# Decoder layer on eight cores: where the second row's context values and last key tile are made, and which slots four weights use

### Which function is being tuned?

```python
# x (16,112,512), ctx (16,375,512), all float32; 16 heads of 32
x = x + attn(layernorm(x))                       # self-attention, low-rank heads
hs = layernorm(x)
q = hs @ Wq.T + bq ; k = ctx @ Wk.T + bk ; v = ctx @ Wv.T + bv
p = softmax(clip(where(mask, q k / sqrt(32), -1e4), -50, 50))
delta = layernorm(rs * ((p v) @ Wo.T + bo)) * gamma + beta
x = x + delta                                    # cross-attention
h = layernorm(x)
x = x + fwht(silu(h @ W1.T) * (h @ W3.T)) @ W2.T # FFN, hidden 2048
```

### What does the change do?

Row 1's value tiles move from ahead of the query projection into the cross-attention, between the steps of row 0 and those of row 1. Row 1's last key tile moves from the fifth unit of self-attention to behind the turning of x. Row 0's value tiles move one unit up. Row 1's output projection moves behind the first `up_rows`, and the turning of its x behind the last. The weights xq, f1, f2, f3 and f4 (and those that reuse their slots) have other slots, with other conditions for refilling; VectorE's and ScalarE's programs follow. No matmul is added or dropped.

```diff
-        "wo": 3, "xq": 4, "xo": 0,
-        "f0": 3, "f1": 1, "f2": 5, "f3": 4, "f4": 2, "f5": 0, ...
+        "wo": 3, "xq": 2, "xo": 0,
+        "f0": 3, "f1": 4, "f2": 1, "f3": 5, "f4": 2, "f5": 0, ...
 # slot_free
-  "xq": ck_ready 8, "f1": cv_ready 6, "f2": cv_ready 6, "f3": cq_ready KC, "f4": x1_done 1
+  "xq": v_ready 2,  "f1": ck_ready 8, "f2": cv_ready 6, "f3": cv_ready 6,  "f4": cq_ready KC
 # TensorE
-                if u < 5:
+                if u < 4:
...
+                elif u == 4:
+                    split_ready("xv")
+                    pe.wait_ge(s["ck_done"], 6)
+                    context_values(0, 0, bank[5])
                 elif u == 5:
                     fold_outputs(0)
...
-            context_values(0, 2, bank[5], range(1, KC))
+            context_values(0, 2, bank[4], (1,))
             pe.wait_ge(s["x1_done"], 1)
-            self_output(1, bank[4])
-            pe.wait_ge(s["cv_done"], 3)
-            context_values(1, 0, bank[5])
-            pe.wait_ge(s["x1_done"], 2)
-            context_values(1, 1, bank[4])
+            self_output(1, bank[5])
+            context_values(0, 2, bank[4], (2, 3))
             for j in range(NB):
                 transpose_x(1, j, bank[6 + j])
-            pe.wait_ge(s["cv_done"], 4)
-            context_values(1, 2, bank[5])
+            pe.wait_ge(s["cv_done"], 3)
+            context_keys(1, 3, bank[4])
             split_ready("xq")
...
-            for s_ in range(NB * KT):
-                cross_scores(s_)
-                if s_:
-                    cross_attend(s_ - 1)
-                if s_ == KT + 1:
-                    cross_output(0)
-            cross_attend(NB * KT - 1)
+            cross_scores(0)
+            cross_scores(1)
+            cross_attend(0)
+            cross_scores(2)
+            cross_attend(1)
+            context_values(1, 0, bank[6])
+            cross_attend(2)
+            context_values(1, 1, bank[7])
+            cross_scores(3)
+            pe.wait_ge(s["cv_done"], 4)
+            context_values(1, 2, bank[6])
+            cross_output(0)
+            cross_scores(4)
+            pe.wait_ge(s["cv_done"], 6)
+            cross_attend(3)
+            cross_scores(5)
+            cross_attend(4)
+            cross_attend(5)
             transpose_x(2, 0, out_bank(0, 1))
-            cross_output(1)
             for c in range(TS):
                 up_rows(0, c)
-                if c == TS - 2:
+                if c == 0:
+                    cross_output(1)
+                if c == TS - 1:
                     transpose_x(2, 1, out_bank(1, 1))
 # VectorE
-            context_values(2, bank[5])
-            add_self(1, bank[4])
+            statistics(1, (0,))
+            add_self(1, bank[5])
             dve.wait_ge(s["x1_done"], 2)
-            statistics(1, range(NB))
+            statistics(1, (1,))
+            context_values(2, bank[4])
+            apply(1, range(NB), 3)
             split_lo("xo", (0,))
-            apply(1, range(NB), 3)
...
+            cross_out(0, 0)
+            cross_out(0, 1)
             cross_out_lo(0)
+            context_values(4, bank[7])
+            clip(3)
+            context_values(5, bank[6])
+            split_lo("f2", (0,))
             delta_statistics(0)
-            clip(KT + 2)
             delta_gamma(0)
+            clip(4)
             add_delta(0)
             statistics(2, (0,))
-            cross_out(1)
+            clip(5)
             apply(2, (0,), 4)
+            cross_out(1, 0)
             x_lo(2, 0, out_bank(0, 1))
+            cross_out(1, 1)
             cross_out_lo(1)
+            rows_hidden(0)
```

More of the change, by code:

```diff
@@ L64 @@
 GROUP_AFTER = {("up", 13): 0}
-CROSS_SPLITS = {0: ("f1", (0,)), 1: ("f1", (1,)), 2: ("f2", (0,)), 4: ("f2", (1,))}
-SLOT = {"wk": 0, "wq": 1, "wv": 2, "ctx0": 0, "xk": 4, "ctx1": 1, "xv": 5, "wo": 3, "xq": 4, "xo": 0,
-        "f0": 3, "f1": 1, "f2": 5, "f3": 4, "f4": 2, "f5": 0, "g0": 3, "g1": 1, "f6": 5, "f7": 4, "g2": 2, "g3": 0}
+SLOT = {"wk": 0, "wq": 1, "wv": 2, "ctx0": 0, "xk": 4, "ctx1": 1, "xv": 5, "wo": 3, "xq": 2, "xo": 0,
+        "f0": 3, "f1": 4, "f2": 1, "f3": 5, "f4": 2, "f5": 0, "g0": 3, "g1": 4, "f6": 1, "f7": 5, "g2": 2, "g3": 0}
 SPLITS = list(SLOT)
@@ L236, in slot_free @@
             for sem_name, value in {
-                    "ctx0": (("k_ready", 2),), "ctx1": (("q_ready", 2),), "xq": (("ck_ready", 8),), "xo": (("cv_ready", 3),),
-                    "f0": (("y1_ready", 2),), "f1": (("cv_ready", 6),), "f2": (("cv_ready", 6),), "f3": (("cq_ready", KC),),
-                    "f4": (("x1_done", 1),), "f5": (("y2_ready", 2),), "g0": (("rows_ready", TS + 1),), "g1": (("rows_ready", TS + 2),),
+                    "ctx0": (("k_ready", 2),), "ctx1": (("q_ready", 2),), "xq": (("v_ready", 2),), "xo": (("cv_ready", 3),),
+                    "f0": (("y1_ready", 2),), "f1": (("ck_ready", 8),), "f2": (("cv_ready", 6),), "f3": (("cv_ready", 6),),
+                    "f4": (("cq_ready", KC),), "f5": (("y2_ready", 2),), "g0": (("rows_ready", TS + 1),), "g1": (("rows_ready", TS + 2),),
                     "f6": (("rows_ready", TS + 3),), "f7": (("rows_ready", TS + 4),), "g2": (("up_ready", 2),), "g3": (("up_ready", 4),),
@@ L439, in rows, with context_keys @@
                 return last
-            def context_keys(n, mt):
-                w, ctx, out = weight("xk"), context(n), bank[4 + mt % 2]
+            def context_keys(n, mt, out=None):
+                w, ctx, out = weight("xk"), context(n), out or bank[4 + mt % 2]
                 for c in range(KC):
@@ L634, in _ @@
                     context_keys((u + 3) // KC, (u + 3) % KC)
+                elif u == 4:
+                    split_ready("xv")
+                    pe.wait_ge(s["ck_done"], 6)
+                    context_values(0, 0, bank[5])
                 elif u == 5:
                     fold_outputs(0)
-                    split_ready("xv")
                     pe.wait_ge(s["ck_done"], 7)
[L639 to L643, removed]
+                    context_values(0, 1, bank[4])
+                elif u == 7:
                     split_ready("wo")
                     pe.wait_ge(s["cv_done"], 1)
-                    self_output(0, bank[4])
+                    self_output(0, bank[5])
                 attend(u)
@@ L650, in _ @@
             pe.wait_ge(s["cv_done"], 2)
-            context_values(0, 2, bank[5], (0,))
+            context_values(0, 2, bank[4], (0,))
             fold_outputs(1)
-            context_values(0, 2, bank[5], range(1, KC))
+            context_values(0, 2, bank[4], (1,))
             pe.wait_ge(s["x1_done"], 1)
-            self_output(1, bank[4])
-            pe.wait_ge(s["cv_done"], 3)
-            context_values(1, 0, bank[5])
-            pe.wait_ge(s["x1_done"], 2)
-            context_values(1, 1, bank[4])
+            self_output(1, bank[5])
+            context_values(0, 2, bank[4], (2, 3))
             for j in range(NB):
                 transpose_x(1, j, bank[6 + j])
-            pe.wait_ge(s["cv_done"], 4)
-            context_values(1, 2, bank[5])
+            pe.wait_ge(s["cv_done"], 3)
+            context_keys(1, 3, bank[4])
             split_ready("xq")
@@ L667, in _ @@
             for mt in range(KC):
-                if mt < 2:
-                    pe.wait_ge(s["cv_done"], mt + 5)
+                if mt == 0:
+                    pe.wait_ge(s["ck_done"], 8)
                 project("xq", (mt,), bank[QUERY_BANK[mt]], "cq_ready")
@@ L673, in _ @@
             pe.wait_ge(s["q2_done"], KC)
-            for s_ in range(NB * KT):
-                cross_scores(s_)
-                if s_:
-                    cross_attend(s_ - 1)
-                if s_ == KT + 1:
-                    split_ready("xo")
-                    pe.wait_ge(s["bo_in"], 16)
-                    cross_output(0)
-            cross_attend(NB * KT - 1)
+            cross_scores(0)
[9 more added lines that the diff above has]
+            context_values(1, 2, bank[6])
+            split_ready("xo")
+            pe.wait_ge(s["bo_in"], 16)
+            cross_output(0)
[5 more added lines that the diff above has]
+            cross_attend(5)
             transpose_x(2, 0, out_bank(0, 1))
-            cross_output(1)
             pe.wait_ge(s["cexp_done"], HQ * NB * KT)
@@ L731, in diagonal_hi, with context_keys @@
                     last.then_inc(s[done], 1)
-            def context_keys(i):
+            def context_keys(i, src=None):
                 n, mt = i // KC, i % KC
                 act.wait_ge(s["ck_ready"], i + 1)
-                act.activation(k2[:, n, mt], bank[4 + mt % 2][:, 0:SE], ACT.Identity, bias=bk[:, mt:mt + 1]).then_inc(s["ck_done"], 1)
+                act.activation(k2[:, n, mt], (src or bank[4 + mt % 2])[:, 0:SE], ACT.Identity, bias=bk[:, mt:mt + 1]).then_inc(s["ck_done"], 1)
             def cross_query(mt):
@@ L848, in _ @@
                     exp(u + 2)
+                if u + 2 < NB * KC - 1:
                     context_keys(u + 2)
```

(62 more changed lines are left out.)

### What does the profiler show before the change?

One profiled execution on the slowest core, in us unless ns is written; L12 is line 12 of the kernel. 1 busy time (PEld: TensorE's weight loads), 2 busy tenths in 40 slices (PEclk: granted clock), 3 DMA queues, 4 the chain that ended last, 5 costly groups with the idle time before them and its releaser, 6 DMA issues. The chain is left out here.

```text
span 235.2 us, 4100 instructions; the slowest of 8 cores (232.4 to 235.2 us)
## 1 busy us (share of the span) xinstructions
PE 195.2 (83%) x1648; PEld 166.6 (71%) x1648; DVE 152.3 (65%) x233; ACT 109.0 (46%) x246; POOL 76.5 (33%) x60
## 2 busy tenths in 40 slices
PE   0159999999999999799893599699949919859993
PEld 0149978988776787699573289699949918647772
DVE  3896895636324689165949648734496899799502
ACT  2255865899853414467241434245547312650300
POOL 3910000222410057012013217268944499044000
PEclk9999999999999999959979689999988985979999
DMA  5997946064512222522200220685325550000002
GB/s 156 247 220 265 208 108 181 3 217 143 151 31 89 89 89 92 178 89 95 92 4 0 92 89 1 115 231 105 98 86 176 178 180 3 0 0 0 3 0 78
DMA packets 8841, 24.58 MB, mean 105 GB/s; under 512 B 1880, under 2 KB 2136, under 8 KB 8822
## 3 DMA queue, kind: packets, MB, share of 16 engines
q1 hardware_dynamic: 8822, 24.32, 35.3%
HBM read 23.85 MB, written 0.46 MB: 103 GB/s over the span
## 5 line engine op out<-in xcount | busy, mean ns | idle before, releaser
L905 DVE TENSOR_TENSOR slot_lo<-raw,slot_hi 128x1024 fp32r<-128x1024 f32 (+1 forms) x28 | 38.7, 1393 | 5.9 <-ACT slot_hi L717 5.9
L717 ACT ACTIVATE slot_hi<-raw 128x1024 fp32r<-128x1024 f32 (+1 forms) x36 | 36.7, 1048 | 9.6 <-DMA raw<-in_wk 5.6
L97 PE MATMUL bank<-xt_hi,slot_hi 128*128 128x224 f32 x112 | 34.0, 303 | 1.8 <-DVE xt_lo L924 1.3
L98 PE MATMUL bank<-xt_lo,slot_hi 128*128 128x224 f32 x112 | 33.5, 299 | 0.0
L99 PE MATMUL bank<-xt_hi,slot_lo 128*128 128x224 f32 x112 | 33.2, 297 | 0.0
L97 PE MATMUL bank<-slot_hi,xt_hi 128*112 128x256 f32 (+1 forms) x88 | 29.0, 329 | 1.0 <-DVE xt_lo L985 1.0
L98 PE MATMUL bank<-slot_lo,xt_hi 128*112 128x256 f32 (+1 forms) x88 | 28.5, 323 | 0.0
L99 PE MATMUL bank<-slot_hi,xt_lo 128*112 128x256 f32 (+1 forms) x88 | 28.3, 321 | 0.0
L350 POOL TENSOR_TENSOR slot_lo<-raw,slot_hi 128x1024 fp32r<-128x1024 f32 (+1 forms) x9 | 19.3, 2147 | 25.7 <-ACT slot_hi L717 25.7
L97 PEld LDWEIGHTS bank<-xt_hi,slot_hi 128*128 128x128 f32 x112 | 24.4, 218 | 2.8 <-DVE xt_lo L924 1.6
L98 PEld LDWEIGHTS bank<-xt_lo,slot_hi 128*128 128x128 f32 x112 | 24.3, 217 | 0.0
(11 more groups left out here) (129 smaller groups left out, 444.1 us busy)
## 6 DMA issues: line engine op xcount, KB each, us to landing
raw<-in_f SPq DMA_DIRECT2D x16, 512.0 KB, 4.0
raw<-in_g SPq DMA_DIRECT2D x8, 512.0 KB, 5.4
raw<-in_wk SPq DMA_DIRECT2D x2, 512.0 KB, 7.4
raw<-in_wq SPq DMA_DIRECT2D x2, 512.0 KB, 10.6
work<-in_wv SPq DMA_DIRECT2D x2, 512.0 KB, 8.5
raw<-in_xk SPq DMA_DIRECT2D x2, 512.0 KB, 9.7
raw<-in_xv SPq DMA_DIRECT2D x2, 512.0 KB, 4.3
raw<-in_wo SPq DMA_DIRECT2D x2, 512.0 KB, 4.3
```

What stands on the lines that cost most here:

```text
L97: pe.matmul(out, w[0], m[0], start=start, stop=False)
L98: pe.matmul(out, w[0], m[1], start=False, stop=False)
L717: act.activation(hi, src, ACT.Copy).then_inc(s["split_hi"], 1)
L905: dve.tensor_tensor(lo, src, f32(hi), ALU.subtract).then_inc(s["split_lo"], 1)
```

### How long did it take before?

| what | value |
|---|---|
| median of three runs | 238.46 us |
| the profiled execution: time, span of its slowest core | 237.51 us, 235.2 us |
| TensorE (PE) busy | 195.2 us, 83% |
| VectorE (DVE) busy | 152.3 us, 65% |
| ScalarE (ACT) busy | 109.0 us, 46% |
| GpSimd (POOL) busy | 76.5 us, 33% |
| mean granted TensorE clock, by core | 0.931 to 0.947 of full speed |
| 97 to 107 us (first cross-attention steps): granted clock, PE busy | 0.66, 9.14 of 10.00 us |
| 114.8 to 126 us (row 0's output projection and last steps) | 0.85, 9.98 of 11.20 us |
| 126 to 134.5 us (between cross-attention and FFN) | 0.77, 2.76 of 8.50 us |
| 149 to 165 us (first product of the FFN) | 1.00, 16.00 of 16.00 us |

### Faster or slower?

The kernel now needs 1.6% more time.

The kernel after takes 240.94 us (median of 4 runs, 240.84 to 241.69) against 237.5 us (4 runs, 236.07 to 238.57): 1.0155 times the time of before, with a 95% interval of 1.0085 to 1.0226. It is slower, not faster. Some executions of every kernel are slower than the others, with the cores of one die at a lower granted clock, and the medians of the experiments leave them out. The ratios and their intervals are estimated from the same runs and are not quotients of these medians. The profiled execution took 241.03 us; its slowest core, whose rows follow, has a span of 239.2 us.

The account below looks back on a forecast made before the run. TensorE was taken to set the pace from self-attention to the FFN, except where cross-attention waits for other engines. 4.5 - 2 + 3.5 = 6 us, less 1 us for half clock, gave 5 us: 233.4 us, range 230 to 237.2.

Parts of the forecast that it names:

- The tail: After the last cross step: row 1's remaining steps and the first FFN product fill TensorE's 5.97 us idle, gaining 3.5 us.
- The start of the query projection: Ahead of cross-attention: 8.4 us of value tiles leave, 3 to 4 us return as idle; projection starts about 4.5 us earlier.
- Cross-attention: Three value tiles return (8.4 us), covering row 0's output chain; its output projection ends 2 us later relative to query projection.
- The FFN behind it: The rest of the FFN, after the tail, shifts with its start.
- The way to no gain that was named: Gaps before the first turn, first FFN product and row 1's: each costs 2 us of half clock; time 238 us.

### Why was the prediction wrong?

**The outcome and its main cause.** The forecast was 233.4 us; the kernel takes 240.94, beside 237.5 before. The main cause of the loss is that VectorE's last clip now runs while GpSimd makes the low part of half of the weight f2, a subtraction: one clip instruction of 3053 ns, where the median is 452, all four of that step together 4.12 us instead of 1.5 to 1.8, on all eight cores. The last attention step waits 2.22 us for it, and the first FFN product behind it starts at half clock on all eight cores (0.52 or 0.53 us for its first matmul). With GpSimd's subtraction moved ahead of the clip, by the order of GpSimd's and ScalarE's programs alone, the clips take 1.51 us, that matmul 0.34 or 0.35, and the kernel after takes 236.81 us, 0.9963 times before: the whole loss. With the same subtraction moved beside the last clip in the kernel before, and nothing else, that kernel slows from 237.61 to 238.86 us. The prediction had no term for it: it put GpSimd's work beside VectorE's at nothing, without a reason. The trace of before held the warning: row 1's normalisation takes 3.83 us there beside two GpSimd subtractions, row 0's 0.54 with GpSimd quiet, and on three cores a single clip takes 1.0 to 1.9 us beside an earlier subtraction.

The Trainium skill, SBUF — State Buffer, section "SBUF: two separate sides", says that VectorE and GpSimd share one pair of SBUF ports, which an instruction of either holds until it ends, on VectorE's side only in its two-port modes or with two SBUF inputs. By that rule the trace agrees, if the clips ran in a two-port mode, which no row names: the clips from SBUF to SBUF were held up (3053 ns), and the reciprocals out of PSUM, beside the same subtraction in before, were not (1.53 and 1.55 us).

**The tail: the step that failed.** The tail is what lies between the end of row 0's output projection and the FFN's second row. The forecast was that row 1's remaining steps and the first FFN product would fill the 5.97 us in which TensorE stood idle, for a gain of 3.5 us. Measured in the medians over the cores: 31.5 us before, 34.0 after, a loss of 2.5. The first FFN product does start 3.7 us earlier (137.4 to 133.7), as forecast, but late by the clip's 2.2 us, and then at half clock. With GpSimd's subtraction moved ahead of the clip the same stretch takes 30.5 us: the clip and the half clock behind it cost 3.5 us here, and without them the step brings 1.0 us of the 3.5. The other 2.5 us were mis-sized, and no run shows by what; the waits that still stand there are 2.15 us ahead of the first FFN product, for which the forecast had none, and 1.0 and 1.7 us ahead of row 1's turn and behind it, for which it had about 2. The new order is not the cause of the loss: with the old tail put back the kernel after takes 242.4 us (two runs). The new tail alone on the kernel before takes 238.96 us, not distinguishable from before, and there the normalisation of row 0 meets the same subtraction (2.55 us instead of 0.54).

**The start of the query projection.** Forecast: 4.5 us earlier, since 8.4 us of value tiles leave the stretch ahead of it and 3 to 4 come back as idle time. Measured: 2.6 us earlier in the median core (91.1 to 88.5), 1.0 on the slowest. Wrong in size: the idle stretch was there (1.94 us ahead of the turn of x), but half a value tile was too little cover, and on the slowest core the turn and part of the key tile ran at half clock behind it. One value tile put back there costs nothing in front and takes 3.1 us off the end (237.84 us).

**Cross-attention.** Forecast: row 0's output projection ends 2 us later, counted from the query projection. Measured: 2.85 us between the two slowest cores (121.49 - 91.06 against 123.34 - 90.06), but 4.6 in the medians (119.2 - 91.1 against 121.2 - 88.5). The mechanism held: the 0.98 us wait and the half clock of that projection are gone. What the tiles can cover was read from the slowest core, and most other cores had less to recover: before, this projection took 4.6 us on the slowest core and 3.0 to 3.1 on six of the others.

**The FFN behind it** was forecast to shift with its start. It made up 1.9 us: from its second row to the last matmul pass 79.3 us before and 77.4 after. No run shows why.

**The way to no gain that was named**, half clock behind each new gap, is real (0.53 us for a first matmul that takes 0.34 at full clock), but it was not the main cause. Ahead of the first FFN product it came with the wait for the clip: with that wait gone it is gone on all eight cores. With one value tile put back as well it stands on two cores again.

**The forecast without the two losses.** With GpSimd's subtraction ahead of the clip and one value tile back ahead of the query projection the kernel takes 235.11 us, 1% below before. The reordering was worth about half of the forecast 5 us, once it was kept clear of these two; 1.7 us of the 7.5 between forecast and measurement stay.

### What carries over to other kernels?

Moving work on one engine moves what its neighbours run beside each other: before a reorder, list which VectorE instructions from SBUF to SBUF will then stand beside GpSimd's long subtractions, and price them by the rows where that already happens. The clip that was held up shows no idle time and no releaser, only a longest duration far above the median (3053 ns against 452), so look for that spread in each line's answer, on every core. Work that stands in a wait can be free there and cost its price elsewhere, as the value tile did here: take away only what exceeds the wait.

### What did the runs show of the hardware?

- Beside GpSimd's instruction for rstd and its subtraction (0.65 and 2.34 us, back to back) a VectorE clip of 452 ns took 3053 ns; a normalisation of 0.54 us took 2.55 us beside a subtraction of 2.34 us and 3.83 us beside two of together 3.61 us. Reciprocals out of PSUM kept their 1.52 to 1.56 us. A short instruction of GpSimd beside the clips grew too: 0.31 us where it takes 0.19.
- The length of a gap alone does not tell the clock behind it. Behind a wait of 2.15 us the first FFN product's first matmul took 0.34 or 0.35 us on all eight cores of the kernel after with GpSimd's subtraction moved ahead. Behind the same 2.15 us it took 0.53 us on three cores of the kernel after, where a wait of 2.22 us had stood shortly before. With a value tile put back as well, the same wait left 0.34 us on five cores and 0.52 and 0.53 on two.
